# Rows of the image as scan blocks, with the convolution and projections issued inside the scan loop

**Profile.** One profiled execution on the slowest core, in us unless ns is written; L12 is line 12 of the kernel. 1 busy time (PEld: TensorE's weight loads), 2 busy tenths in 40 slices (PEclk: granted clock), 3 DMA queues, 4 the chain that ended last, 5 costly groups with the idle time before them and its releaser, 6 DMA issues. The chain is left out here.

```text
span 26544.6 us, 666713 instructions
## 1 busy us (share of the span) xinstructions
PE 23214.7 (87%) x228292; PEld 16814.3 (63%) x228292; DVE 19303.8 (73%) x16762; ACT 14201.3 (53%) x35615; POOL 8959.4 (34%) x24623
## 2 busy tenths in 40 slices
PE   8777777777777779999999999999999999999766
PEld 5455555553333347777777777777777777777433
DVE  4566666663222249999999999999899999999422
ACT  3344444443333346666666666666666666666211
POOL 0000000001111135555555555555455555555211
PEclk9888888888888889999999999999999999999887
DMA  4322222223444531111111111111111111111222
GB/s 149 102 73 73 73 74 75 73 73 72 81 84 83 85 55 29 29 28 29 29 28 29 29 30 29 28 29 28 28 29 29 28 29 29 29 29 28 72 85 83
DMA packets 3475062, 1389.93 MB, mean 52 GB/s; under 512 B 2792505, under 2 KB 3293370, under 8 KB 3471563
## 3 DMA queue, kind: packets, MB, share of 16 engines
q1 hardware_dynamic: 3471563, 1345.32, 21.2%
HBM read 862.66 MB, written 482.15 MB: 51 GB/s over the span
## 5 line engine op out<-in xcount | busy, mean ns | idle before, releaser
L1688 DVE TENSOR_TENSOR_SCAN s_hs<-s_dA,s_wB_ps 128x1024 f32<-128x1024 f32 x6272 | 14002.4, 2274 | 1054.8 <-PE s_wB_ps L1729 1041.4
L1794 ACT ACTIVATE s_dA<-s_dt_ps,s_A_sb 128x256 f32<-128x256 f32 x25088 | 9846.5, 478 | 4900.9 <-PE s_dt_ps L1741 4895.0
L1723 PE MATMUL s_wB_ps<-s_x_diag,s_b_rows 72*128 72x128 bf16 x50176 | 6629.1, 313 | 126.7 <-issue 98.3
L1723 PEld LDWEIGHTS s_wB_ps<-s_x_diag,s_b_rows 72*128 72x128 bf16 x50176 | 5142.6, 130 | 1538.9 <-issue 753.5
L1741 PE MATMUL s_dt_ps<-s_dt_rows,s_pick 72*128 72x512 bf16 x12544 | 4289.0, 387 | 82.2 <-DMA s_dt_rows<-DTR 34.7
L1729 PE MATMUL s_wB_ps<-s_g,s_ident 128*128 128x32 f32 x25088 | 3670.2, 270 | 0.0
L1729 PEld LDWEIGHTS s_wB_ps<-s_g,s_ident 128*128 128x128 f32 x25088 | 3569.9, 203 | 130.3 <-POOL s_g L1594 129.7
L1755 PE MATMUL s_fan_ps<-s_hs,s_c_cols 128*32 128x128 f32 x100352 | 3438.5, 278 | 1.0 <-DVE s_hs L1688 1.0
L1755 PEld LDWEIGHTS s_fan_ps<-s_hs,s_c_cols 128*32 128x32 f32 x100352 | 2580.8, 110 | 747.5 <-issue 581.9
L1594 POOL TENSOR_TENSOR s_g<-s_dA,s_hs 128x64 f32<-128x64 f32 x4704 | 2032.9, 432 | 2183.9 <-DVE s_hs L1688 1498.6
L1610 POOL TENSOR_TENSOR s_own<-s_fan,s_mask 128x128 f32<-128x128 f32 x3136 | 1251.4, 399 | 3296.6 <-ACT s_fan L1805 3296.6
(11 more groups left out here) (188 smaller groups left out, 21397.0 us busy)
## 6 DMA issues: line engine op xcount, KB each, us to landing
s_x_diag<-XR SPq DMA_DIRECT2D x3136, 72.0 KB
b_k_sel<-KT SPq DMA_DIRECT2D x1568, 64.0 KB, 1.8
b_v_sel<-VN SPq DMA_DIRECT2D x1568, 64.0 KB, 2.2
DTR<-p_dts SPq DMA_DIRECT2D x168, 448.0 KB, 4.6
s_dt_rows<-DTR SPq DMA_DIRECT2D x784, 96.0 KB
p_x_halo<-XI SPq DMA_DIRECT2D x56, 1120.0 KB, 8.4
XI<-b_xi SPq DMA_DIRECT2D x56, 896.0 KB, 4.0
XG<-p_xg SPq DMA_DIRECT2D x56, 896.0 KB, 8.1
```

Of the source, the lines that this page charges most:

```text
L1688: nc.vector.tensor_tensor_scan(flat(hs[:, j % RING, :, :, :]), flat(dA[u % 2][:, st, HP * half:HP * half + HP, :, :]), wB_ps[:, j % 2, :, ...
L1723: nc.tensor.matmul(by_time[:, NTAU * tg:NTAU * tg + NTAU, :], b_rows[v][:, NTG * st + tg, p, :], x_diag[u % 2][:, :, NTG * st + tg, p, :], ...
L1794: step = nc.scalar.activation(dA[u % 2][:, :, :, d, :].rearrange("n s p t -> n p s t"), dt_ps[:, f % 2, i, :].rearrange("n (p s t) -> n p ...
```

**Starting point.**

| | us |
|---|---|
| median of three runs | 26523.91 |
| profiled execution | 26546.99 |
| its span on the core | 26544.6 |
| VectorE busy | 19303.8 |
| TensorE busy | 23214.7 |
| ScalarE busy | 14201.3 |
| GpSimd busy | 8959.4 |

**Computes.**

```python
x = _layernorm(src, ln1_g, ln1_b) @ w_in + b_in
x = conv_general_dilated(x, conv_w, (1, 1), 'SAME', feature_group_count=512) + conv_b
x = gelu(x).reshape(B, L, 512)                       # B = 8, L = 56 * 56
dt_raw, Bm, Cm = split(x @ w_x, [16, 80], axis=-1)   # 16, 64, 64 columns
dt = softplus(dt_raw @ w_dt + dt_bias)
A = -exp(A_log)                                      # 512 x 64
def step(h, (xt, dtt, Bt, Ct)):
    h = exp(dtt[:, :, None] * A) * h + (dtt * xt)[:, :, None] * Bt[:, None, :]
    return h, einsum('bdn,bn->bd', h, Ct)
y = scan(step, 0, ...) + x * D_skip
out = src + (_layernorm(y, ln2_g, ln2_b) @ w_out + b_out)
```

**Modification.**

`phase_steps` is gone; its work is issued in small pieces from inside the scan loop, two image rows ahead of the scan (rows 0 and 1 are made ahead of the loop). A block is now an image row of 56 tokens, there are 56 of them, and a tile has 14 tokens: 56 * 128 = 7168 tiles. Each channel of a tile has 15 slots: the first has decay 0 and takes the carried state, written into PSUM by a ScalarE copy (`seed`) after the outer product, and so GpSimd's two operations for a tile and the identity matmuls go. An outer product is one of 7 tokens (4 matmuls of 224 columns in a tile), and the scan of a tile is two instructions of 480 elements, each in a PSUM bank of its own. ScalarE's order in a tile is two decay activations, the seed, two decay activations, then pieces of the row work. The PSUM buffer of the contraction becomes a single one, and one bank is for the row work. The softplus and the splits that VectorE did go to GpSimd in pieces of 448 columns. The layouts of the tensors in DRAM follow the image rows.

```diff
-                sp.dma_start(XI[bass.ds(g // NWIN, 1), :, :, bass.ds((g % NWIN) * T + W, T)]
-                             .rearrange("b t p n -> p (b t) n"), xi[:, :, :]).then_inc(xi_stored, 16)
+                for t in range(DT):
+                    rows = XI[t, :, bass.ds((g % NWIN) * WS + 1, WS), bass.ds((g // NWIN) * W, W)]
...
-TB = 64
-NTB = H * W // TB
+TB = W
+NTB = H
 NDG = 16
 GD = DN // NDG
 PAIRS_B = NB // 2
-TS = 16
+HP = PAIRS_B // 2
+TS = 14
 NST = TB // TS
-NTAU = 4
-NTG = TS // NTAU
-NBLK = NST * NTG
+TAU = 7
+NG = TS // TAU
+NSG = NST * NG
+SL = TS + 1
 NSP = 3
-KROW = NTAU * 2 * NSP * NSP
-CPS = T // TB
+KT = 2 * NSP * NSP
+KROW = TAU * KT
 NQ = 4
 QD = GD // NQ
 SROW = NQ * 2 * NSP
-
-
-def phase_steps(nc, a, XI, XG, DTR, XR, BR, CTR):
+DROW = 3 * SROW
+TAPS = CK * CK
+NTT = 4
+SLOTS = NTT * P
+NSLOT = 2 * TAU * NSG * PAIRS_B
+
+
...
+        dA = [sb(f"dA{v}", [P, NST, PAIRS_B, GD, SL]) for v in range(2)]
+        x_diag = [sb(f"x_diag{v}", [KROW, TAU, NSG, PAIRS_B, GD], BF16) for v in range(2)]
+        dt_rows = [sb(f"dt_rows{v}", [DROW, QD, PAIRS_B * TB], BF16) for v in range(2)]
+        b_rows = [sb(f"b_rows{v}", [KROW, NSG * PAIRS_B, P], BF16) for v in range(2)]
+        c_raw = sb("c_raw", [P, PAIRS_B, TB])
+        c_cols = [sb(f"c_cols{v}", [P, PAIRS_B * NST, NG, 2, 16]) for v in range(2)]
+        hs = sb("hs", [P, RING, HP, GD, SL])
+        carry = sb("carry", [P, NDG, 2, HP, GD])
...
+        wB_ps = ps("wB_ps", [P, 2, HP, 512])
+        dt_ps = ps("dt_ps", [P, 2, 512])
+        fan_ps = ps("fan_ps", [P, 512])
+        row_ps = ps("row_ps", [P, 512])
...
+        CONV, LOW, BC, TURN, QUART, QLEN = 16, 60, 65, 72, 76, 12
...
+            def store_x(n, first, last):
+                if first == 0:
+                    sp.wait_ge(row_pool, by_pool(n, "xs23"))
+                for g in reversed(range(first, last)):
+                    for j in range(NSP):
+                        rows = XR[bass.ds(n, 1), :, g // 2, g % 2, j]
+                        sp.dma_start(rows.rearrange("r e k d -> k (r e) d"),
+                                     xs[j][32 * (g % 4):32 * (g % 4) + 32, g // 4, :].rearrange("k (e d) -> k e d",
+                                                                                              e=NDG)
+                                     ).then_inc(x_stored[j], 16)
...
+            def load_x(y, u, v):
+                for x in range(TAU):
+                    src = XR[bass.ds(y, 1), u, x].rearrange("r h j k (i d) -> (r h j) i (k d)", i=1)
+                    sp.dma_start(x_diag[v % 2][KT * x:KT * x + KT, x, :, :, :].rearrange("k s p n -> k (s p n)"),
+                                 src.broadcast_to([2 * NSP, NSP, NSG * PAIRS_B * GD])).then_inc(x_loaded[v], 16)
...
-            def start_tile(tb, u, j):
-
-                unit = NDG * tb + u
-                K, st, half = NJ * unit + j, j // 2, j % 2
-                head = dA[u % 2][:, st, HP * half:HP * half + HP, :, 0]
-                if j == 0:
-                    pool.wait_ge(dA_ready, FILLS * unit + FILLS)
-                wait(pool, wB_ready, K - RING + 1)
-                if j < 2:
-                    state = carry[:, u, half, :, :]
-                    wait(pool, carried, 2 * (unit - NDG) + half + 1)
-                else:
-                    state = hs[:, (j - 2) % RING, :, :, TS - 1]
-                    pool.wait_ge(scanned, K - 1)
-                nc.gpsimd.tensor_tensor(g0[:, j % RING, :, :], head, state, ALU.mult).then_inc(g0_ready, 1)
-                pool.wait_ge(g0_ready, K + 1)
-                nc.gpsimd.tensor_tensor(head, head, head, ALU.subtract).then_inc(dA_cut, 1)
-
...
+                if t < DT and o == 3:
+                    pool.wait_ge(row_act, by_act(n, f"exp{t}"))
+                    if t > 0:
+                        pool.wait_ge(row_pool, by_pool(n, f"dts2{t - 1}"))
+                    else:
+                        wait(pool, row_pool, by_pool(n - 1, "dts23"))
+                    nc.gpsimd.tensor_tensor(by_four(rest), by_four(ex), ones_four, ALU.add).then_inc(row_pool, 1)
+                    pool.wait_ge(row_pool, by_pool(n, f"plus{t}"))
+                    nc.gpsimd.tensor_tensor(by_four(rest), by_four(rest), ones_four, ALU.subtract
+                                            ).then_inc(row_pool, 1)
+                if t < DT and o == 4:
+                    pool.wait_ge(row_act, by_act(n, f"ln{t}"))
+                    pool.wait_ge(row_pool, by_pool(n, f"fix{t}"))
+                    nc.gpsimd.tensor_tensor(ex[:, :], ex[:, :], rest[:, :], ALU.subtract).then_inc(row_pool, 1)
+                    nc.gpsimd.tensor_tensor(dt[:, :], dt[:, :], lg[:, :], ALU.add).then_inc(row_pool, 1)
+                if t < DT and o == 5:
+                    pool.wait_ge(row_pool, by_pool(n, f"sum{t}"))
+                    nc.gpsimd.tensor_tensor(dt[:, :], dt[:, :], ex[:, :], ALU.add).then_inc(row_pool, 1)
+                    pool.wait_ge(row_pool, by_pool(n, f"dt{t}"))
+                    if t > 0:
+                        pool.wait_ge(row_full, full(n, f"xt{t - 1}"))
+                    else:
+                        wait(pool, row_full, full(n - 1, "xt3"))
+                    for h in range(2):
+                        last = nc.gpsimd.tensor_tensor(in_slots(dtx[:, :], h), in_tokens(dt[:, :], h),
+                                                       in_tokens(xg[:, t, :], h), ALU.mult)
+                    last.then_inc(row_pool, 1)
...
+            def scan(y, u, j):
+                K, st, half = NJ * (NDG * y + u) + j, j // 2, j % 2
+                if j == 0:
+                    dve.wait_ge(dA_ready, FILLS * (NDG * y + u) + FILLS)
+                dve.wait_ge(seeded, K + 1)
                 dve.wait_ge(wB_ready, K + 1)
-                wait(dve, fanned, NST * (NDG * tb + u) + st - 1)
+                wait(dve, fanned, NST * (NDG * y + u) + st - 1)
                 if j in (2, 3):
-                    wait(dve, carried, 2 * (NDG * tb + u) + j - 3)
-                nc.vector.tensor_tensor_scan(flat(hs[:, j % RING, :, :, :]),
-                                             flat(dA[u % 2][:, st, HP * half:HP * half + HP, :, :]),
-                                             wB_ps[:, j % 2, :, :].rearrange("p b n -> p (b n)"), 0.0, ALU.mult,
-                                             ALU.add).then_inc(scanned, 1)
...
+            def rest_steps(n, s):
...
+                t, o = (s - QUART) // QLEN, (s - QUART) % QLEN
+                if 0 <= t < DT and o == 10:
+                    dve.wait_ge(row_act, by_act(n, f"xs0{t}"))
+                    if t > 0:
+                        dve.wait_ge(row_pool, by_pool(n, f"xs2{t - 1}"))
+                    else:
+                        wait(dve, row_pool, by_pool(n - 1, "xs23"))
+                    nc.vector.tensor_tensor(x_rest[:, :, :], row_ps[:, :].rearrange("p (k c) -> p k c", k=NTT),
+                                            xs[0][:, :, t * P:(t + 1) * P], ALU.subtract).then_inc(row_dve, 1)
...
+            def outer(y, v, u, j):
...
                     p = HP * half + i
-                    by_time = wB_ps[:, j % 2, i, :].rearrange("p (d t) -> p t d", t=TS)
-                    for tg in range(NTG):
-                        nc.tensor.matmul(by_time[:, NTAU * tg:NTAU * tg + NTAU, :],
-                                         b_rows[v][:, NTG * st + tg, p, :],
-                                         x_diag[u % 2][:, :, NTG * st + tg, p, :],
-                                         start=tg == 0, stop=False, skip_group_check=True)
-                pe.wait_ge(g0_ready, K + 1)
-                for i in range(HP):
-                    last = nc.tensor.matmul(wB_ps[:, j % 2, i, :].rearrange("p (d t) -> p d t", t=TS)[:, :, 0],
-                                            ident[:, :], g0[:, j % RING, i, :], start=False, stop=True,
-                                            skip_group_check=True)
+                    by_time = wB_ps[:, j % 2, i, 0:GD * SL].rearrange("p (d t) -> p t d", t=SL)
+                    for g in range(NG):
+                        last = nc.tensor.matmul(by_time[:, 1 + TAU * g:1 + TAU * g + TAU, :],
+                                                b_rows[v][:, (NG * st + g) * PAIRS_B + p, :],
+                                                x_diag[u % 2][:, :, NG * st + g, p, :],
+                                                start=g == 0, stop=g == NG - 1, skip_group_check=True)
                 last.then_inc(wB_ready, 1)
 
...
-                wait(pe, fan_taken, q - 1)
-                if isinstance(q, int) and q == 0:
-                    pe.wait_ge(a_exp, 1)
+                wait(pe, fan_taken, q)
                 if u == 0 and st == 0:
-                    pe.wait_ge(c_ready, tb + 1)
-                for x in range(NTG):
+                    pe.wait_ge(c_ready, y + 1)
+                for g in range(NG):
                     for p in range(PAIRS_B):
                         last = nc.tensor.matmul(
```

(165 more changed lines are left out.)

925 lines of the change are left out of this document (400 added, 525 removed).

**Forecast.** VectorE was taken to bound the scan loop: 7168 tiles at 2.43 us make 17.42 ms, plus 0.25 ms for rows made ahead and set-up, plus 7.96 ms unchanged, giving 25650 us, range 24800 to 27000.

**Outcome.** The edit cost 2.8% of the run time.

The changed kernel takes 27291.9 us (median of 4 runs, 27253.19 to 27309.24), the one before 26533.25 us beside it (4 runs): a ratio of 1.0283, 95% interval 1.0265 to 1.03. The forecast was 25650 us, range 24800 to 27000. The profiled execution has a span of 27303.4 us.

What follows compares the result with a forecast made beforehand.

Steps and rivals of the forecast that it cites:

- 18566 us (separate phase and scan loop) are replaced and the rest stays: From first convolution matmul (6161 us) to last scan's end (about 24727 us): 18566 us replaced; other 7.96 ms nearly unchanged.
- a tile's scan work at 2.21 us: VectorE in the scan loop: 2.09 us by elements plus an estimated 0.12 for the second instruction, 2.21 us a tile.
- the rows made ahead and the set-up at 0.25 ms: Ahead of the scan loop: making rows ahead and set-up were to add 0.25 ms to the loop's time.
- 2.1 us, just below VectorE: ScalarE's work a tile in the loop: 1.57 us busy, 0.25 for the seed, 0.27 for row work.
- I put the idle time at 0.22: VectorE's idle time a tile in the loop, as some row work delays seeds: 0.22 us, making a tile 2.43 us.
- 17.42 ms: The whole scan loop: 7168 tiles at 2.43 us each.
- a way to a slower kernel: Scan loop: outer product, spread, decays and seed chain longer than a scan; 2.70 us a tile, 27.6 ms; slower 0.25.
- GpSimd's state product and the identity matmuls leave the path: Scan loop: both no longer lie on the path to a scan, and the ScalarE seed enters it; no size given.

**Why the kernel became slower, and where the prediction failed.**

The main cause is the waiting that came into the scan loop through ScalarE's order. In the changed kernel a small ScalarE copy of the carried state, the seed, has to land in PSUM before VectorE can scan a tile. It stood behind two decay activations that no scan of that tile needs, and between table loads that came in with the row work (convolution, GELU, projections and softplus of a row two ahead). Without these two causes the kernel took 25158.89 us, 2133 us less.

The change took 3149 us off the start of the kernel and gave 3675 us back in the loop and 232 us behind it. The loop's price, by what each part gave when it was taken away:

| taken away from the changed kernel | us won, device time | us won, scan loop in the trace |
|---|---|---|
| the seed's place behind two decays (seed issued first, nothing left out) | 1126 | 1122 |
| ten ScalarE table loads a row | 1003 | 979 |
| both | 2133 | 2091 |
| 8 of 9 convolution matmuls of the row work | 448 | 377 |
| all row work of rows 2 to 55 | 1629 | 1620 |
| all row work, and the seed first | 3426 | 3432 |

The kernel before took 26533, 26616 and 26502 us beside these kernels, so the first column is good to some 0.1 ms.

- **The seed's place.** ScalarE works in order, and the change put the 0.28 us copy of the carried state, for which every scan waits, behind two decay activations (0.67 us together). In the first tile of each group of 32 channels these decays wait until the last scan has freed their buffer, so that VectorE idled for about 1.07 us at nearly every one of the 896 group starts, some 0.9 ms. With the copy issued first and nothing else changed the kernel took 26166 us, a ratio of 0.9828 to the kernel before. The order of two calls decides between slower and faster. On the queues the Trainium skill (Perfetto Trace Analysis, "Tensor Engine Instruction (MATMUL, LD_WEIGHTS)") says that ScalarE, VectorE and GpSimd are strict FIFO; this case agrees: in the trace the seed of a group's first tile begins 0.67 us after decays ahead of which ScalarE had stood idle for 1.84 us.
- **The table loads.** The row work takes one GELU and four logarithms a row into a loop of exponentials, ten loads of 1.28 us. Before, the logarithms and GELUs lay in a phase of their own. In the loop each pair around a logarithm opened a gap of 2.72 us, mostly with one of about 1.4 us behind it. Replacing the GELU and the logarithms by functions that need no load won 1003 us, more than the 0.69 ms that the loads last.
- **The convolution matmuls.** In tiles with a tap (one convolution matmul) TensorE is busy for all of the 5.0 us of two tiles, where VectorE needs 4.29; leaving out 8 of 9 taps won 448 us, 377 of them in the loop.
- **The rest.** In the loop, tables (979) and taps (377) make 1356 of the 1620 us that all the row work costs; the last 0.26 ms was not split, and no run leaves out both. Row work and the seed's place together cost 3426 us, more than their single prices of 1629 and 1126. VectorE's idle time before scans fell from 3132 us to 2133 with the seed first, to 1729 without row work and to 210 with both: while either stays, part of what the other would give is lost in waiting.

The prediction, point by point:

- It said that 18566 us (separate phase and scan loop) are replaced and the rest stays. The rest did not quite: behind the last scan the kernel takes 232 us more, 36.6 us against 32.5 for each of 56 strips. The last phase fetches and stores with up to twice as many transfers of half the size, and TensorE's wait for its input grew from 640 to 862 us in the trace. That the transfers are the cause is argued from the trace; no run has it.
- It put a tile's scan work at 2.21 us, with 0.12 us in it for a second instruction's fixed cost that came from no row. Measured were 2.16 us, and the traces give 0.055 us an instruction: right, on the careful side.
- It put the rows made ahead and the set-up at 0.25 ms. They took 0.395 (6161 to 6556 us): 0.15 ms short, 0.03 of it because the phase before ends 34 us later than it did.
- **The step that failed** is the next one: ScalarE's work summed to "2.1 us, just below VectorE", and from that sum "I put the idle time at 0.22". ScalarE's busy time came out as said, 6187 of 8000 us or 2.03 us a tile. But the sum of its busy time says nothing of when the seed comes. Idle time and small pieces were 0.45 us a tile (18696.7/7168 = 2.61 less 2.16), twice the guess, and the loop took 18.70 instead of 17.42 ms: 1.28 of the 1.64 ms by which the time was missed. With it 25.65 + 1.28 + 0.15 + 0.23 = 27.31 ms.
- It had named a way to a slower kernel: a seed at the end of a chain of outer product, spread (the matmuls that lay out dt for the decays) and decays, longer than a scan, priced at 2.70 us a tile and 27.6 ms, with 0.25 for slower. The measured 2.61 us a tile is close to that price partly by luck. The named chain is there in the plain tiles, where it leaves VectorE idle for 0.20 us in two tiles. The gap of 1.07 us at a group start comes from another wait of the decays, that for the last scan of the group before, and the table loads and taps, which it did not name on this way, cost more than the seed's place did (979 and 377 us of the loop, against 1122). The code showed the group start's wait: `decay` at the first fill of a group waits for `scanned` of the whole group before, and `seed` came behind it. The kernel before has the same wait, but there GpSimd, not ScalarE, started the tile, and its decays stood idle for TensorE in 2620.6 of 2623.0 us.
- That GpSimd's state product and the identity matmuls leave the path was right, and the new tiles themselves are cheap: with the seed first and no row work the loop took 15.26 ms against 15.02. VectorE's fixed time for each instruction and the fifteenth slot cost 0.24 ms net, less than the 1.07 ms of added busy time (15073.6 against 14002.4 us), because the old waits went (1054.8 us before, 209.5 here).

**What to carry to other kernels.**

When work moves to an engine that works in order, compare the queue around the one instruction that the bottleneck waits for, not the engine's busy sum: place that instruction ahead of everything that has slack, above all ahead of a call that itself waits for the bottleneck. Before work is spread into a loop as small pieces, count the function tables that it switches; a switch inside the loop costs the gap it opens, not its own length (1003 us here for loads that last 0.69 ms).

**What the runs showed of the hardware.**

- TensorE's granted clock fell after a gap. The windows view of the kernel after, around one logarithm and its two table loads (columns: window, its length, busy time of TensorE, its weight loads, VectorE, ScalarE and GpSimd, granted clock, DMA share, GB/s):

```profile
14124.00:14131.00 7.00, 5.09 (x38) 2.47 (x34) 6.49 (x6) 6.97 (x18) 3.70 (x7) 1.00 0.05 14
14131.00:14134.50 3.50, 1.35 (x6) 0.55 (x6) 0.78 (x2) 3.47 (x9) 3.42 (x8) 1.00 0.14 42
14134.50:14138.50 4.00, 4.00 (x24) 1.98 (x25) 3.60 (x4) 1.74 (x7) 3.60 (x7) 0.57 0.29 59
```

  TensorE is busy for 1.35 of 3.5 us while ScalarE loads tables, and in the 4 us that follow its granted clock is 0.57, mostly the lower level of 1.2 GHz. The four matmuls of an outer product take 1.67 us there instead of 0.93, and the contraction ahead of them 1.60 instead of 1.03. By the order of the instructions that makes most of the gap of 1.39 us that VectorE has there behind the one of 2.72; no run has the clock apart from the loads. Without the table loads the clock from 14000 to 22000 us was 0.99 instead of 0.96, so that part of their price may be the clock's.
- A table load takes 1.28 us and no more: the load starts 0.02 us after the decays ahead of it, the logarithm 0.01 us after the load, and the decays 0.02 us after the second load. The Trainium skill (ScalarE: Activation LUTs, "What ACT_TABLE_LOAD costs") gives 1.283 us for the load and about 1.38 us for a drain in every switch; the trace agrees on the load and shows no drain. The same page ("Table sets: the hidden batching unit") says that one set holds both exp and ln, so that one load serves both. This program loads a table each way between the two, 4 times a row, so that whoever counts on the shared set has to look for the loads in the trace.
- The scan runs at 2.09 ns an element and 0.055 us an instruction, worked out from 8 instructions of 1024 elements in 17.53 us before and 43 of 480 in 45.43 us in the kernel with the seed first and no row work. It puts the two 480-element scans of a tile at 2.11 us. The Trainium skill (DVE: opcode table, instruction layouts, handler registers and perf-mode slots, "6. Datapath and trigger behaviour") says that `tensor_tensor_scan` runs at half throughput; these numbers give the rate, and no run here has a full rate beside it.
